# Moving the PSUM copies of a selective scan's front work from VectorE to ScalarE, with a new order for the convolution and the SiLU

## The chip, the cores and the metric

The kernel runs on one core of one Trainium2 chip. A core has five engines that run side by side and meet only at semaphores: TensorE (PE in the profile, with PEld for its weight loads), VectorE (DVE), ScalarE (ACT), GpSimd (POOL) and SyncE (SP), which here only issues DMAs. Each engine takes its instructions strictly in the order in which they are written. The metric is the device time of one execution in microseconds (us); lower is better.

## The reference, cut to what matters

The whole block is a bidirectional Mamba layer (selective state-space scan), then a transformer layer with a mixture of experts. The change touches only the scan. For each of 2 batches and 2048 tokens, in both directions, it computes:

```python
x_in, z = jnp.split(u @ in_proj_w.T, 2, axis=-1)          # 512 channels
xc   = silu(causal_conv4(x_in, conv_w) + conv_b)
dt, Bm, Cm = jnp.split(xc @ xp_w.T, [64, 80], axis=-1)    # 16 states
dt   = softplus(dt @ dt_w.T + dt_b)
dA   = exp(dt[:, :, None] * A)                            # per step of time
h    = dA * h + (dt * xc)[:, :, None] * Bm[:, None, :]
y    = einsum('bdn,bn->bd', h, Cm) + D * xc
```

## The kernel before, in words

The program runs in stages, one after the other. The scan stage works through 16 units: 2 batches, 4 chunks of 512 tokens, 2 directions. A unit f has 64 steps j = 4n + m: 16 states n, and for each of them 4 blocks m of 128 channels. For one state of a unit the engines do this:

- ScalarE spreads the row of B over dt*x transposed (`spread_b`, L561, four instructions of 128x512, written to dBxT) and takes the exponential for the decay (`decay`, L556, four instructions, written to dA).
- TensorE transposes dBxT back into one of three PSUM banks (`inject`, L813, tile bx), one step at a time, and adds the products with C of eight steps earlier to an accumulator in PSUM (`add`, L823, tile acc).
- VectorE runs the recurrence of a step (`scan`, L721, 128x512, out of bx and dA into hh).
- GpSimd multiplies hh by the row of C, two blocks at a time (L507, tile hC), and saves the last column as state (L505).

dA has two buffers, so that `decay` of state n waits for the scans of state n-2. The banks of bx let `inject` run up to three steps ahead of the scans. The last injection of a unit, step 63, uses the bank of step 61, so it waits for that scan; and `spread_b` for the first state of the next unit waits for all 64 injections.

Beside its own steps, each unit prepares others, which is called the front work. It all passes through one PSUM bank, fr. TensorE fills the bank with a "group", another engine empties it and counts `fr_out`, and only then may TensorE fill it again. There are 14 groups to a unit, in this order, and each is an instruction at a fixed step of TensorE's program:

- the projection of unit f+1 (`proj`, L771, in four parts at steps 7 to 10), which needs the SiLU of that unit; ScalarE copies it out (L526);
- B transposed (step 15), copied out by ScalarE (L530);
- four groups of dt for unit f+1 (`dt_of`, L785, steps 18, 21, 24, 27): VectorE reads each for a relu (L692), then ScalarE for an absolute value (L538);
- four groups of the convolution for unit f+2 (`conv`, L762, steps 29, 33, 38, 43), which VectorE copies out with the bias added (`conv_out`, L686, tile xc);
- four groups of dt*x transposed for unit f+1 (`turn_dtx`, L793, steps 49, 51, 53, 55), which VectorE copies out (`turned_out`, L697, tile dtxT).

Between these come the softplus on ScalarE (L543, L548, L552: exponential, one plus, logarithm, each 128x2048), GpSimd (L483) and VectorE (L668, L674), the product dt*x on VectorE (`times_x`, L679), and the SiLU of unit f+2 on ScalarE (`silu`, L518 with its own table load, L519 with the load that brings back the table of exponential and logarithm). ScalarE also empties the accumulator of the unit before (`evacuate`, L570, at n = 2); the first `add` of a unit, at step 11, waits for it.

ScalarE's program of a unit is a loop over n: `spread_b` for state n+1, then what `middle(n)` lists, then `decay` for state n+1, then what `tail(n)` lists. VectorE's is a loop over the steps with the front work behind given steps. SyncE issues the loads: the rows of C in four groups of four states (`load_c`, L439) and, four DMAs for each block m, the inputs of the convolution (`load_x`, L430, two buffers xs).

Of the kernel before, what the change touches and what calls it, by code (L numbers as in the profile page):

```python
# [17 lines left out]
ALU = mybir.AluOpType  # L18
# [325 lines left out]
def scan_channels(nc, k, xin, crows, y, convw, convb, xpw, dtw, dtb, alog, dskip):  # L344

    with Stage(nc, "scan") as s:
# [41 lines left out]

        FR_PROJ, FR_BT, FR_DT, FR_NEXT, FR_TURN, FR_ALL = 0, 1, 2, 6, 10, 14
        FR_BEGIN = 18  # L390

        HELD_HC, HELD_H, HELD_SAVED, HELD_BX = 16, 8, 2, 8
        LAG = 8
        AT_DT, AT_NEXT, AT_TURN, AT_SKIP = (18, 21, 24, 27), (29, 33, 38, 43), (49, 51, 53, 55), (14, 16, 19, 22)

# [25 lines left out]
        def _(sp):  # L421
# [32 lines left out]
            with sp.Fori(0, B) as b:  # L454
                for c in range(NC):
                    for d in range(2):
                        f = (b * NC + c) * 2 + d
                        first = f * FR_ALL + FR_BEGIN
                        nb, nc_ = (b, c + 1) if c + 1 < NC else (1 - b, 0)
                        store_c(f, d)  # L460
                        sp.wait_ge(stored_c, f * 16 + 16)
                        for g in range(2):
                            load_c(f, d, g)
                        sp.wait_ge(fr_mm, first)
                        hold(sp, k)
                        for m in range(2):
                            load_x(nb, nc_, d, m)
                        load_c(f, d, 2)
                        for m in range(2, DT):
                            sp.wait_ge(fr_mm, first + FR_NEXT + m - 1)  # L470
                            hold(sp, k)
                            load_x(nb, nc_, d, m)
                        load_c(f, d, 3)

# [38 lines left out]
        @block.scalar  # L513
        def _(act):
            def silu(d, f, group):

                act.wait_ge(fr_out, group + 1)
                act.activation(xc[d][:, :, :], xc[d][:, :, :], ACT.Silu).then_inc(silu_ok, 1)  # L518
                act.preload_act_table_set(EXP_AND_LN)  # L519
# [13 lines left out]
            def dt_out(d, f, m, group):  # L533
                if m == 0 and not (isinstance(f, int) and f == 0):

                    act.wait_ge(dt_ok, f)
                act.wait_ge(relu_ok, f * DT + m + 1)
                act.activation(ee[:, m, :], fr[:, :], ACT.Abs, bias=db[:, d, m:m + 1]).then_inc(fr_out, 1)  # L538

            def front_exp(f, group):  # L540
# [35 lines left out]
            act.wait_ge(a_raw, 1)  # L576
            act.activation(an[:, :, :, :], an[:, :, :, :], ACT.Exp).then_inc(a_raw, 1)
            silu(0, 0, 3)
            proj_out(0, 4)
# [5 lines left out]
            front_log(0)  # L585
            silu(1, 1, 17)
            act.wait_ge(a_ready, 1)
# [6 lines left out]
            def unit(b, c, d, f):  # L594
                o, g, first = 1 - d, f + 1, f * FR_ALL + FR_BEGIN

                def middle(n):
# [13 lines left out]
                    if n == 9:  # L611
                        front_log(g)

                def tail(n):
                    if n == 3:
                        store(f)
                    if n == 4:
                        dt_out(o, g, 0, first + FR_DT)
                    if n == 6:
                        dt_out(o, g, 3, first + FR_DT + 3)  # L620
                    if n == 12:
                        silu(d, f + 2, first + FR_NEXT + 3)

# [21 lines left out]
        def _(dve):  # L645
# [34 lines left out]

            def conv_out(d, f, m, group):
                if m == 0 and not (isinstance(f, int) and f < 2):
                    dve.wait_ge(skip_ok, f - 1)
                    dve.wait_ge(front_ok, f - 1)
                dve.wait_ge(fr_mm, group + 1)
                dve.tensor_scalar(xc[d][:, m, :], fr[:, :], cb[:, d, m:m + 1], None, ALU.add).then_inc(fr_out, 1)  # L686

            def relu(d, f, m, group):
# [5 lines left out]

            def turned_out(d, j, group):
                dve.wait_ge(fr_mm, group + 1)
                dve.tensor_copy(dtxT[d][:, j, :], fr[:, :]).then_inc(fr_out, 1)  # L697

            for m in range(DT):
                conv_out(0, 0, m, m)  # L700
            for m in range(DT):
# [3 lines left out]
            times_x(0, 0)  # L705
            for j in range(JT):
                turned_out(0, j, 10 + j)
            for m in range(DT):
                conv_out(1, 1, m, 14 + m)

            def scan(d, f, n, m):
# [12 lines left out]
            def unit(b, c, d, f):  # L724
# [3 lines left out]
                for n in range(NS):  # L728
                    for m in range(DT):
                        scan(d, f, n, m)  # L730
                        at = n * DT + m
                        if at in AT_DT:
                            i = AT_DT.index(at)
                            relu(o, g, i, first + FR_DT + i)
                        if at in AT_NEXT:
                            i = AT_NEXT.index(at)
                            conv_out(d, f + 2, i, first + FR_NEXT + i)
                        if at in AT_TURN:
                            i = AT_TURN.index(at)
                            turned_out(o, i, first + FR_TURN + i)  # L740
                    if n == 8:
# [9 lines left out]
        def _(pe):  # L751
# [88 lines left out]
            def unit(b, c, d, f):  # L840
                o, g, first = 1 - d, f + 1, f * FR_ALL + FR_BEGIN
                for j in range(SUB):
# [10 lines left out]
                    if j in AT_TURN:  # L853
                        t = AT_TURN.index(j)
                        turn_dtx(g, t, first + FR_TURN + t)
                    inject(d, f, j)
                    for a in adds.get(j, []):
# [1452 lines left out]
```

## Time and profile before

| | |
|---|---|
| median of 3 runs | 4528.11 us (4522.4 to 4532.35) |
| the profiled execution's own time | 4532.35 us |
| its span in the trace | 4530.8 us |
| scans, first to last start | 256.5 to 1943.4 us |
| busy: PE, DVE, ACT, POOL | 78%, 65%, 58%, 39% of the span |

The busy shares are averages over all stages, and the scan stage is some 1690 us of the span. What an instruction is worth there has to be read inside a unit. The unit used below is the one whose first `spread_b` starts at 1096.54 us; the next unit's starts at 1202.39 us. Times in the rows are in us from the start of the span.

In a timeline row the columns are start, duration, engine, line, operation, output and inputs, the count of merged instructions, and in square brackets how long the engine was idle before, with the engine that ended the wait. A row with "x4" or "x8" covers that many instructions back to back. They overlap by about 0.1 us, so the next start, and not the duration, gives their pace.

### The profile page before, as it was taken

What the parts mean: (1) busy time and instruction counts of PE and PEld (TensorE: products, weight loads), DVE (VectorE), ACT (ScalarE), POOL (GpSimd) and SP (SyncE); (2) the same over time, 40 slices, a digit from 0 to 9 for tenths busy, and PEclk for the clock granted to TensorE, in tenths of its full rate; (3) what the DMA queues carried; (4) which work ended last, traced back from release to release, by engine and by line L of the source; (5) the groups of instructions that cost most, each with busy time, mean ns of one, the idle gap of its engine ahead of it and who ended that gap; (6) DMA issues with size and microseconds to landing.
All of it is one profiled execution on the core that took longest, in us unless ns stands there. A gap on an engine that the chain in (4) does not pass through costs nothing. (4 is left out here: it accounts for less than half of the span.)

```text
span 4530.8 us, 69527 instructions
## 1 busy us (share of the span) xinstructions
PE 3530.7 (78%) x20742; PEld 2164.3 (48%) x20742; DVE 2943.0 (65%) x4398; ACT 2645.4 (58%) x4174; POOL 1752.8 (39%) x1132
## 2 busy tenths in 40 slices
PE   8478778887878777847776888888888884599990
PEld 4156666666666666635551222222222223366660
DVE  4279888888888889846675666666666665311105
ACT  3278888888888889836561555555555550111110
POOL 0068888888888888833341000000000002200006
PEclk9689999999999999978885999999999996799995
DMA  6543333333333333335542010000101004322105
GB/s 204 132 105 92 85 87 103 93 93 95 85 85 98 91 94 85 84 133 197 178 168 82 25 27 24 25 24 21 27 24 27 25 11 141 102 77 76 66 29 185
DMA packets 183442, 385.72 MB, mean 85 GB/s; under 512 B 21763, under 2 KB 96630, under 8 KB 168624
## 3 DMA queue, kind: packets, MB, share of 16 engines
q1 hardware_dynamic: 129360, 285.61, 22.0%
q10 hardware_dynamic: 39760, 51.81, 3.3%
q0 software_dynamic: 13968, 43.97, 2.9%
q8 instruction: 174, 2.85, 0.3%
q14 instruction: 180, 1.47, 0.1%
HBM read 272.97 MB, written 110.91 MB: 85 GB/s over the span
## 5 line engine op out<-in xcount | busy, mean ns | idle before, releaser
L721 DVE TENSOR_TENSOR_SCAN scan_hh<-scan_dA,scan_state,scan_bx 128x512 f32<-128x512 f32 x1024 | 1252.9, 1265 | 186.7 <-PE scan_bx L813 150.1
L507 POOL TENSOR_TENSOR scan_hC<-scan_hh,scan_cbc 128x1024 f32<-128x1024 f32 x512 | 1275.0, 2500 | 175.0 <-PE scan_acc L823 88.3
L1459 DVE TENSOR_REDUCE attend_mx<-attend_s 128x1 f32<-128x512 f32 (+1 forms) x1360 | 780.9, 608 | 347.6 <-PE attend_s L1589 225.4
L813 PE MATMUL scan_bx<-kept_ident,scan_dBxT 128*128 128x128 f32 x4096 | 676.6, 292 | 185.2 <-DVE scan_hh L721 119.8
L823 PE MATMUL scan_acc<-kept_ident,scan_hC 128*128 128x128 f32 x4128 | 661.1, 288 | 82.8 <-POOL scan_hC L507 59.8
L561 ACT ACTIVATE scan_dBxT<-scan_dtxT,scan_bt 128x512 f32<-128x512 f32 x1028 | 655.7, 711 | 80.6 <-PE scan_bx L813 80.4
L813 PEld LDWEIGHTS scan_bx<-kept_ident,scan_dBxT 128*128 128x128 f32 x4096 | 504.9, 150 | 367.3 <-DVE scan_hh L721 255.6
L556 ACT ACTIVATE scan_dA<-scan_dt,scan_an 128x512 f32<-128x512 f32 x1028 | 660.8, 712 | 32.0 <-DVE scan_hh L721 32.0
L1553 ACT ACTIVATE attend_full<-attend_s 128x1024 f32<-128x1024 f32 x384 | 391.9, 1025 | 334.8 <-PE attend_s L1616 330.8
L1589 PE MATMUL attend_s<-attend_kt,attend_qt 96*128 96x512 bf16 (+1 forms) x1360 | 482.8, 373 | 130.9 <-DVE attend_mx L1459 74.8
L823 PEld LDWEIGHTS scan_acc<-kept_ident,scan_hC 128*128 128x128 f32 x4128 | 519.6, 150 | 102.0 <-POOL scan_hC L507 75.2
L1437 POOL DMA_DIRECT2D scratch_attnT<-attend_out x16 | 7.9, 496 | 1327.1 <-DVE attend_out L1493 1327.1
L1589 PEld LDWEIGHTS attend_s<-attend_kt,attend_qt 96*128 96x128 bf16 x1360 | 129.4, 97 | 626.7 <-DVE attend_mx L1459 517.5
L1616 PE MATMUL attend_s<-attend_qt,attend_kt 99*128 99x512 bf16 (+3 forms) x1284 | 363.5, 355 | 0.0
L2074 DVE TENSOR_TENSOR experts_yt<-experts_py,experts_b2t 128x256 f32<-128x256 f32 x64 | 27.2, 425 | 423.2 <-PE experts_py L2121 423.2
L1557 ACT ACTIVATE attend_diag<-attend_s 128x512 f32<-128x512 f32 (+3 forms) x512 | 192.7, 440 | 183.4 <-PE attend_s L1619 180.5
L2088 ACT ACTIVATE experts_hid<-experts_ph,experts_b1t 128x512 f32<-128x512 f32 x128 | 87.5, 687 | 249.8 <-PE experts_ph L2112 249.7
L2112 PE MATMUL experts_ph<-experts_xT,experts_w1t 128*128 128x512 f32 x512 | 222.9, 595 | 12.6 <-DVE experts_xT L2069 10.9
L2121 PE MATMUL experts_py<-experts_w2t,experts_hid 128*128 128x256 f32 x1024 | 222.3, 379 | 0.0
L2121 PEld LDWEIGHTS experts_py<-experts_w2t,experts_hid 128*128 128x128 f32 x1024 | 194.6, 190 | 29.9 <-issue 3.8
L1634 PE MATMUL attend_pv<-attend_full,attend_vs 128*32 128x512 f32 x1536 | 206.3, 609 | 0.0
L2053 POOL DMA_DIRECT2D scratch_exp_out<-experts_yt x16 | 12.2, 760 | 484.9 <-DVE experts_yt L2074 484.9
(219 smaller groups left out, 4554.9 us busy)
## 6 DMA issues: line engine op xcount, KB each, us to landing
scan_xs<-scratch_xin SPq DMA_DIRECT2D x288, 256.0 KB, 6.2
scan_cbc<-scratch_crows SPq DMA_DIRECT2D x64, 1024.0 KB, 4.8
scratch_qk<-mix_heads ACTq DMA_DIRECT2D x64, 384.0 KB, 10.1
scratch_y<-scan_uu ACTq DMA_DIRECT2D x17, 1024.0 KB
attend_qt<-scratch_qk SPq DMA_DIRECT2D x34, 384.0 KB, 3.7
attend_kt<-scratch_qk SPq DMA_DIRECT2D x34, 384.0 KB, 4.4
mix_yf<-scratch_y SPq DMA_DIRECT2D x10, 1024.0 KB, 9.0
mix_yb<-scratch_y SPq DMA_DIRECT2D x10, 1024.0 KB, 12.5
```

The costliest lines, as they stand in the source:

```text
L507: pool.tensor_tensor(hC[n % 2][:, ms, :], h[:, ms, :], rows.unsqueeze(1).broadcast_to([P, 2, C]), ALU.mult).then_inc(hc_ok, 1)
L556: act.activation(dA[n % 2][:, m, :], dt[d][:, m, :], ACT.Exp, scale=an[:, d, m, n:n + 1]).then_inc(da_ok, 1)
L561: last = act.activation(dBxT[turned_slot(n)][:, j, :], dtxT[d][:, j, :], ACT.Copy, scale=bt[d][:, j, NS + n:NS + n + 1])
L721: dve.tensor_tensor_scan(hh[n % 2][:, m, r], dA[n % 2][:, m, r], bx[bank(j)][:, r], state[:, d, n, m:m + 1], ALU.mult, ALU.add).then_inc(h ...
L813: last = pe.transpose(bx[bank(j)][:, t * P:(t + 1) * P], dBxT[turned_slot(n)][:, t, m * P:(m + 1) * P], k["ident"][:, :])
L823: last = pe.matmul(acc[:, j, m * P:(m + 1) * P], hC[n % 2][:, m, j * P:(j + 1) * P], k["ident"][:, :], start=a == 0, stop=False, is_transp ...
L1459: dve.tensor_reduce(mx[:, t, c:c + 1], s1[v % 2][:, 0:w], AX_X, ALU.max).then_inc(s1_read, 1)
L1553: last = act.activation(buf[:, 2 * half:2 * half + 2, :], s2[st % 2][:, :, :], ACT.Exp)
L1589: last = pe.matmul(s1[v % 2][:, 0:w], qt[j1][0:STACK, t * P:(t + 1) * P], kt_[j1][0:STACK, c * C:c * C + w], start=True, stop=c < t // JT)
L1616: last = pe.matmul(s2[st % 2][:, r, o:], kt_[j][:, kt * P:(kt + 1) * P], qt[j][:, qc * C + o:(qc + 1) * C], start=True, stop=quad < qc)
L2112: last = pe.matmul(ph[q % 2][:, :], w1t[i][:, m, f * P:(f + 1) * P], xT[:, m, ch * C:(ch + 1) * C], start=m == 0, stop=m == KD - 1)
L2121: last = pe.matmul(py[j % 2][:, :], hid[ch][:, f, (j % JT) * P:(j % JT + 1) * P], w2t[i][:, f, :], start=f == 0, stop=f == FT - 1)
```

## The change

VectorE loses `conv_out` and `turned_out`; ScalarE gets both, as activations with the functions Identity and Copy. The convolution's first three groups move to steps 30, 36 and 41. The fourth moves behind the four `turn_dtx` groups, to step 58 (`AT_LAST`, group `FR_LAST`), so that in a unit the turned groups have the numbers 9 to 12 and it has 13. The SiLU of unit f+1 ran at n = 12 of unit f-1, more than 50 steps ahead of the projection that reads it; now it runs in `tail(0)` of unit f, behind the decays for state 1, and the projection reads it from step 7 on. SyncE issues the fourth load of C rows before the loads of blocks 2 and 3 of the convolution's input, and not after them.

```diff
-        FR_PROJ, FR_BT, FR_DT, FR_NEXT, FR_TURN, FR_ALL = 0, 1, 2, 6, 10, 14
+        FR_PROJ, FR_BT, FR_DT, FR_NEXT, FR_TURN, FR_LAST, FR_ALL = 0, 1, 2, 6, 9, 13, 14
-        AT_DT, AT_NEXT, AT_TURN, AT_SKIP = (18, 21, 24, 27), (29, 33, 38, 43), (49, 51, 53, 55), (14, 16, 19, 22)
+        AT_DT, AT_NEXT, AT_TURN, AT_LAST, AT_SKIP = (18, 21, 24, 27), (30, 36, 41), (49, 51, 53, 55), 58, (14, 16, 19, 22)
@@ sync
-                        load_c(f, d, 2)
+                        for g in range(2, 4):
+                            load_c(f, d, g)
                         for m in range(2, DT):
                             sp.wait_ge(fr_mm, first + FR_NEXT + m - 1)
                             hold(sp, k)
                             load_x(nb, nc_, d, m)
-                        load_c(f, d, 3)
@@ scalar
+            def conv_out(d, f, m, group):
+                if m == 0 and not (isinstance(f, int) and f < 2):
+                    act.wait_ge(skip_ok, f - 1)
+                    act.wait_ge(front_ok, f - 1)
+                act.wait_ge(fr_mm, group + 1)
+                act.activation(xc[d][:, m, :], fr[:, :], ACT.Identity, bias=cb[:, d, m:m + 1]).then_inc(fr_out, 1)
+            def turned_out(d, j, group):
+                act.wait_ge(fr_mm, group + 1)
+                act.activation(dtxT[d][:, j, :], fr[:, :], ACT.Copy).then_inc(fr_out, 1)
...
-            silu(1, 1, 17)
+            for j in range(JT):
+                turned_out(0, j, 10 + j)
+            for m in range(DT):
+                conv_out(1, 1, m, 14 + m)
...
                 def middle(n):
+                    if n == 11:
+                        conv_out(d, f + 2, 2, first + FR_NEXT + 2)
+                    if n in (13, 14):
+                        turned_out(o, 2 * n - 25, first + FR_TURN + 2 * n - 25)
+                    if n == 15:
+                        conv_out(d, f + 2, 3, first + FR_LAST)
                 def tail(n):
+                    if n == 0:
+                        silu(o, g, first - 1)
+                    if n in (8, 9):
+                        conv_out(d, f + 2, n - 8, first + FR_NEXT + n - 8)
+                    if n in (12, 13):
+                        turned_out(o, 2 * n - 24, first + FR_TURN + 2 * n - 24)
-                    if n == 12:
-                        silu(d, f + 2, first + FR_NEXT + 3)
@@ vector
-                        if at in AT_NEXT:
-                            i = AT_NEXT.index(at)
-                            conv_out(d, f + 2, i, first + FR_NEXT + i)
-                        if at in AT_TURN:
-                            i = AT_TURN.index(at)
-                            turned_out(o, i, first + FR_TURN + i)
@@ tensor
+                    if j == AT_LAST:
+                        conv(d, first + FR_LAST, f + 2, 3)
```

In the program as it is built, ScalarE's queue at the start of the first unit holds, before the change, the last decays for state 1 and right behind them the spreading for state 2 (L561, into dBxT2):

```order
 L556 ACTIVATE scan_dA1<-scan_dt0,scan_an 128x512
 L629 REGISTER_ALU
 L561 ACTIVATE scan_dBxT2<-scan_dtxT0,scan_bt0 128x512 x4
 L555 ISA
 L556 ACTIVATE scan_dA0<-scan_dt0,scan_an 128x512
```

and after it (the spreading is L573 there, the decay L568):

```order
 L568 ACTIVATE scan_dA1<-scan_dt0,scan_an 128x512
 L525 ISA
 L526 ACT_TABLE_LOAD
 L526 ACTIVATE scan_xc1<-scan_xc1 128x2048
 L527 ACT_TABLE_LOAD
 L656 REGISTER_ALU
 L573 ACTIVATE scan_dBxT2<-scan_dtxT0,scan_bt0 128x512 x4
 L567 ISA
 L568 ACTIVATE scan_dA0<-scan_dt0,scan_an 128x512
```

Two table loads and a SiLU of 128x2048 now stand between them.

On the same engine, at n = 8 of a unit, this now stands between the last decay for state 9 and the spreading for state 10; before the change the two were neighbours:

```order
 L568 ACTIVATE scan_dA1<-scan_dt0,scan_an 128x512
 L520 REGISTER_ALU
 L521 ACTIVATE scan_xc0<-scan_fr,scan_cb 128x512
 L656 REGISTER_ALU
 L573 ACTIVATE scan_dBxT1<-scan_dtxT0,scan_bt0 128x512 x4
 L564 ACTIVATE scan_dtx<-scan_uu 128x2048
```

The L521 row is the copy of the convolution's first group, which frees the bank fr. On TensorE the second group of the convolution (L765, before the change L762 at step 33) comes between the addition at step 35 and the injection of step 36:

```order
 L826 MATMUL scan_acc<-kept_ident,scan_hC 128x128 x4
 L763 REGISTER_ALU
 L765 MATMUL scan_fr<-scan_xs,scan_taps 32x512 x4
 L813 REGISTER_ALU
 L814 REGISTER_ALU
 L816 MATMUL scan_bx<-kept_ident,scan_dBxT 128x128 x4
```

Since TensorE works in order, the injection of step 36 waits until the bank has been freed by that L521.

## Rows read from the trace of the kernel before

**Rows 1.** Busy time of each engine in one whole unit, then stretches of it.
```profile
core 0: us, PE busy (x) PEld busy (x) DVE busy (x) ACT busy (x) POOL busy (x), PEclk, DMA share, GB/s
1096.54:1202.39 105.85, 84.88 (x614) 69.84 (x613) 94.28 (x80) 94.27 (x143) 88.33 (x51) 0.92 0.33 91
1096.54:1128.50 31.96, 26.85 (x190) 22.97 (x189) 23.98 (x21) 31.96 (x52) 25.87 (x17) 0.89 0.54 143
1145.40:1159.40 14.00, 11.82 (x98) 8.51 (x99) 12.78 (x12) 14.00 (x20) 10.99 (x5) 1.00 0.70 151
```

**Rows 2.** Groups in 250 to 2050 us: busy, mean ns, then idle before, by releaser.
```profile
L686 DVE TENSOR_SCALAR scan_xc<-scan_fr,scan_cb 128x512 f32<-128x512 f32 x64 | 46.4, 724 | 0.0
L538 ACT ACTIVATE scan_ee<-scan_fr,scan_db 128x512 f32<-128x512 f32 x64 | 43.7, 683 | 71.3 <-DVE scan_dt L692 71.3
```

**Rows 3.** Timeline of ScalarE in the unit.
```profile
1096.54 2.56 ACT L561 ACTIVATE scan_dBxT<-scan_dtxT,scan_bt 128x512 f32<-128x512 f32 x4 [4.64 <-PE scan_bx L813]
1099.00 2.54 ACT L556 ACTIVATE scan_dA<-scan_dt,scan_an 128x512 f32<-128x512 f32 x4
...
1125.80 0.27 ACT L530 ACTIVATE scan_bt<-scan_fr 128x128 f32<-128x128 f32 x1
...
1144.75 0.69 ACT L538 ACTIVATE scan_ee<-scan_fr,scan_db 128x512 f32<-128x512 f32 x1 [1.59 <-DVE scan_dt L692]
...
1158.83 2.55 ACT L561 ACTIVATE scan_dBxT<-scan_dtxT,scan_bt 128x512 f32<-128x512 f32 x4
...
1182.79 1.28 ACT L518 ACT_TABLE_LOAD   x1
...
1187.31 2.56 ACT L561 ACTIVATE scan_dBxT<-scan_dtxT,scan_bt 128x512 f32<-128x512 f32 x4
```

**Rows 4.** Timeline of VectorE in the unit; the L721 rows are scans.
```profile
1101.86 2.45 DVE L721 TENSOR_TENSOR_SCAN scan_hh<-scan_dA,scan_state,scan_bx 128x512 f32<-128x512 f32 x2 [3.73 <-ACT scan_dA L556]
...
1127.96 1.28 DVE L721 TENSOR_TENSOR_SCAN scan_hh<-scan_dA,scan_state,scan_bx 128x512 f32<-128x512 f32 x1 [1.86 <-ACT scan_dA L556]
...
1158.91 3.61 DVE L721 TENSOR_TENSOR_SCAN scan_hh<-scan_dA,scan_state,scan_bx 128x512 f32<-128x512 f32 x3
...
1177.23 5.96 DVE L721 TENSOR_TENSOR_SCAN scan_hh<-scan_dA,scan_state,scan_bx 128x512 f32<-128x512 f32 x5
...
1194.51 9.47 DVE L721 TENSOR_TENSOR_SCAN scan_hh<-scan_dA,scan_state,scan_bx 128x512 f32<-128x512 f32 x8
```

**Rows 5.** Timeline of TensorE: before dt, a convolution group, and after an idle time.
```profile
1126.12 1.12 PE L785 MATMUL scan_fr<-scan_pr,scan_wrk 64*128 64x512 f32 x2 [0.91 <-ACT scan_bt L530]
...
1150.13 1.06 PE L762 MATMUL scan_fr<-scan_xs,scan_taps 128*32 128x512 f32 x8
1151.13 0.66 PE L813 MATMUL scan_bx<-kept_ident,scan_dBxT 128*128 128x128 f32 x4
...
1153.37 0.60 PE L823 MATMUL scan_acc<-kept_ident,scan_hC 128*128 128x128 f32 x4
...
1178.56 1.11 PE L813 MATMUL scan_bx<-kept_ident,scan_dBxT 128*128 128x128 f32 x4 [4.56 <-DVE scan_hh L721]
```

**Rows 6.** Granted clock of TensorE (ninth column) in 2 us pieces after that idle time.
```profile
1178.00:1180.00 2.00, 1.45 (x7) 1.45 (x8) 2.00 (x3) 1.01 (x2) 1.84 (x2) 0.50 0.00 0
...
1182.00:1184.00 2.00, 2.00 (x16) 2.00 (x15) 1.61 (x3) 1.93 (x2) 2.00 (x3) 0.75 0.02 4
```

**Rows 7.** SyncE's queue: the loads of x, then the fourth load of C rows.
```profile
1146.82 6.46 SPq L430 DMA_DIRECT2D scan_xs<-scratch_xin  x8
1161.23 0.35 SPq L439 DMA_DIRECT2D scan_cbc<-scratch_crows  x1
```

**Rows 8.** Landing time of x's DMAs in 1096 to 1206 us.
```profile
DMA to landing us min/median/max: 3.7/6.1/9.5
```

**Rows 9.** ScalarE ahead of the first unit.
```profile
246.74 1.91 ACT L518 ACTIVATE scan_xc<-scan_xc 128x2048 f32<-128x2048 f32 x1 [30.68 <-DVE scan_xc L686]
...
249.96 2.56 ACT L556 ACTIVATE scan_dA<-scan_dt,scan_an 128x512 f32<-128x512 f32 x4
```

More of the change, by code:

```diff
@@ L577, in _ @@
             act.activation(an[:, :, :, :], an[:, :, :, :], ACT.Exp).then_inc(a_raw, 1)
+            for m in range(DT):
+                conv_out(0, 0, m, m)
             silu(0, 0, 3)
@@ L585, in _ @@
             front_log(0)
-            silu(1, 1, 17)
+            for j in range(JT):
+                turned_out(0, j, 10 + j)
+            for m in range(DT):
+                conv_out(1, 1, m, 14 + m)
             act.wait_ge(a_ready, 1)
@@ L679, in times_x @@
                 dve.tensor_tensor(dtx[:, :, :], dt[d][:, :, :], xc[d][:, :, :], ALU.mult).then_inc(front_ok, 1)
[L681 to L686, printed above, removed]
             def relu(d, f, m, group):
@@ L693, in relu @@
                                   ).then_inc(relu_ok, 1)
[L695 to L700, printed above, removed]
             for m in range(DT):
@@ L705, in _ @@
             times_x(0, 0)
[L706 to L709, printed above, removed]
             def scan(d, f, n, m):
```

## The prediction

> **What bounds the kernel now.** I read the busy time of one unit first. In 105.85 us VectorE and ScalarE are busy for the same 94.3 us, GpSimd for 88.3, TensorE for 84.9 [rows 1]. No engine is full, and two are equally near to it, so the totals decide nothing: each stretch has to be asked which queue it follows. The idle times of ScalarE answer that. They are 4.64 us ahead of the first spreading [rows 3] and 71.3 us over the stage, 4.5 us a unit, ahead of the absolute values of dt, where ScalarE waits for VectorE's relu [rows 2]; the rest is small and lies behind step 44. In between there are two stretches without any gap: from the first spreading at 1096.54 to 1128.50, 31.96 us busy in 31.96, and from 1145.40 to 1159.40, 14.00 in 14.00 [rows 1].
>
> The first of these carries the path. ScalarE's copy of B transposed starts at 1125.80 [rows 3]; TensorE, which had waited 0.91 us for it, starts the first dt group at 1126.12 [rows 5]; that group stands ahead of the injection of step 18, and scan 18 starts at 1127.96 after 1.86 us of idle time [rows 4]. So from the first spreading to scan 18 the length of the unit is the length of ScalarE's queue, and whatever is put into it there is paid in full. What VectorE has in that stretch is slack.
>
> **Part 1, the SiLU in tail(0).** Before, the table load, the SiLU and the second load start at 1182.79 and the next spreading at 1187.31 [rows 3]: 4.52 us, behind step 44, where ScalarE is ahead and idles 4.64 us soon after. So its old place was free and leaving it brings nothing. The new place is inside the stretch without a gap: +4.52 us. `conv_out` of block 3 now also stands there, behind the first spreading. Its nearest row is the absolute value of dt, the same bank, shape and a bias by pointer: 0.69 us [rows 3], about 0.6 with the overlap. Together **+5.1 us** at scan 18. The projection's wait for the SiLU lies within this: the SiLU ends some 13.6 us after the first spreading starts, about 1.5 us late for step 7, but scan 8 waits longer, for the spreading behind the second load, and the bank of accumulations waits for an evacuation that is 5.1 us later too. GpSimd is set back with them.
>
> Can something later take these 5.1 us back? The relu waits do not: there ScalarE waits for VectorE's relu, which follows scan 18, which is late itself; both engines move together. The 4.64 us at the unit's end neither, since the first spreading waits for injection 63, and this for scan 61.
>
> A rule of the Trainium skill bears on the price. What the rows show is 4.52 us for two table loads of 1.28 us each with a SiLU between, and no gap beside them [rows 3]. The page "ScalarE: Activation LUTs", section "What ACT_TABLE_LOAD costs", adds about 1.38 us of drain to every switch of the set; by that the part would be an estimated 2.8 us dearer a unit, 44 us in all. The trace does not agree with it here, and the sum goes by the row.
>
> **Part 2, the copies from fr, steps 28 to 63.** VectorE's copy with bias takes 724 ns, ScalarE's read of the same bank with bias 683 [rows 2], so ScalarE is no worse at one. The same page's rules for kernel authors give additions to VectorE; for this shape, float32 out of PSUM, the trace does not agree.
>
> VectorE loses four copies of about 0.65 us and four of about 0.7: 5.4 us a unit. But fr is now freed at ScalarE's place in its queue. ScalarE has no gap from the last absolute value, at 1144.75, on; the decays for state 9 end at 1158.83 [rows 1, 3]. `conv_out` of block 0 then ends at 1159.4. TensorE may only then start the second convolution, which stands ahead of injection 36. At full clock that is 1.00 us, and 0.66 for the injection [rows 5]: scan 36 starts at 1161.2 instead of 1158.91 [rows 4], 2.3 us late. TensorE will have idled from 1153.97 [rows 5] to 1159.5, 5.5 us. After an idle time of 4.56 us [rows 5] its granted clock was 0.50 for some 4 us, the lower level of 1.2 GHz, and an injection took 1.11 us [rows 5, 6]. I take this for likely: +1.0 for the convolution, +0.45 and +0.5 for the next two injections, 1.9 us.
>
> From scan 36 to scan 44 it was 18.32 us (1158.91 to 1177.23, [rows 4]); without two copies of 0.65 it is 17.0. So scan 44 starts at 1178.2 (full clock) or 1180.1 (half). From there to the last scan's end it was 26.75 us (to 1194.51 + 9.47, [rows 4]). The four copies go, -2.8. A new wait comes at step 58: the spreading for state 15 waits for injection 55, then follow on ScalarE 2.45 us of spreading and 0.5 of the fourth turned copy, and on TensorE 1.0 of convolution and 0.5 to 0.7 of injection 58, 4.8 us against 3.5 for the scans 55 to 57 (1.17 each, [rows 4]): +1.3. That makes 25.2, and an end at 1203.4 or 1205.3 against 1203.98. Part 2 is thus worth between -0.6 and +1.3 us a unit. I take **+1.0**, near the half clock. The freed 5.4 us of VectorE are eaten by waits for ScalarE.
>
> **Part 3, what the rows bound only.** The load of C rows was issued at 1161.23, when GpSimd had gone through state 7 [rows 7], and now stands ahead of x's loads, which were issued from 1146.82. The x of the convolution at step 41 then is issued from 1161.6, four DMAs in 3.2 us (half of 6.46, [rows 7]), and lands 3.7 to 9.5 us after issue, median 6.1 [rows 8]: 1171 by the median, 1174.3 at the latest. It is wanted at about 1170.5, so the wait is 0 to 3.8 us, by the median 0.5 at most. A second bound: TensorE idles some 2.6 us ahead of the first additions, since the evacuation is late. If the half clock follows, it loses up to 2.1 us of work, of which its 0.91 us of idle time [rows 5] take the first part: 0 to 1.2. Together I take **+0.4**.
>
> **Part 4, ahead of the first unit.** The SiLU of unit 1 and its table load leave the path: from 246.74 to 249.96 [rows 9], **-3.2 us once**. The moved copies wait for TensorE there on either engine: 0.
>
> The sum: 16 x (5.1 + 1.0 + 0.4) - 3.2 = +101 us. On the profiled execution (4532.35 us, 1.55 us around its span) this is 4633; the median of the runs is 4.2 us lower, 4528.11, so I predict **4629 us**, slower by 2.2%. By the lower bounds, 16 x 4.5 - 3.2 = +69, 4597; by the upper ones, 16 x (5.1 + 1.3 + 2.3) - 3.2 = +136, 4664.
>
> **The rivals.**
> *VectorE is the bound and its relief shows.* Nothing waits for ScalarE, and 5.4 us a unit fall away: -87 us, 4441. It would need a lead of ScalarE over the scans of more than 5.1 us at step 8. For it: VectorE's busy time is as high as ScalarE's [rows 1]. Against it: ScalarE's 31.96 us without a gap, and scan 18's idle time. It decides from the point where the stretch up to scan 18 does not grow.
> *The delay of part 1 is taken back at dt.* ScalarE waits 4.5 us a unit for the relus; if the scans 18 to 27 were not tied to scan 18's delay, only 0.6 + 1.0 would be left: +22, 4550. For it, the idle time is there. Against it, its releaser is VectorE itself.
> *The x load is late.* The convolution at step 41 waits for its DMA by the longest landing, 3.8 us: 16 x (6.1 + 3.8) - 3.2 = +155, 4683. For it: C's load of 1 MB is just ahead in the queue. Against it: the median landing.
>
> **How the numbers follow.** The forecast has a chance of 0.72, the late x load 0.13, the delay taken back 0.10, VectorE as the bound 0.05. The range for 8 in 10 takes the forecast's own bounds and a part of the late load: 4585 to 4674. A measurement of this kernel tells a change of over 0.2%, 9 us, from none: slower 0.92, within 0.2% 0.02, faster 0.06 (with a little for an error that I do not see).
>
> **What would show it.** In the changed kernel's trace ScalarE should be busy without a gap for some 37 us from the first spreading of a unit, with the table loads about 10.4 us into it, and scan 8 should have an idle time of near 3 us. Scan 18 should start 36.5 us after the first spreading (31.4 before). Scan 36 should wait for injection 36, and this for ScalarE's copy, with TensorE's clock at 0.50 there. Scan 58 should have an idle time of about 1 us. Units should be 112 us long. The prediction is wrong if scan 18 does not move, and its size is wrong if steps 28 to 63 take less than 0.6 us less or more than 1.3 us more than before.

## The result, and the profile after

The changed kernel takes 4646.39 us by the median of 4 runs (4637.85 to 4652.92); the kernel before, timed beside it, takes 4530.23. The ratio is 1.0254 with a 95% interval of 1.0226 to 1.0283. The prediction said 4629, 17 us too low, inside its range. The execution that the profiler recorded is shorter than all four timed ones, 4628.16 us. So the trace accounts for 95.8 us of the 116 us between the medians; where the other 20 us are, no trace here shows.

| | before | after |
|---|---|---|
| profiled execution, us | 4532.35 | 4628.16 |
| scans, first to last start, us | 256.5 to 1943.4 | 251.8 to 2046.9 |
| from there to the end of the span, us | 2587.4 | 2579.7 |
| busy: PE, DVE, ACT, POOL | 78%, 65%, 58%, 39% | 77%, 61%, 59%, 38% |

The scan stage grew from 1686.9 to 1795.1 us: 108.2 us, 6.8 a unit (6.5 predicted). It starts 4.7 us earlier, and the stages behind it, whose code is the same, were 7.7 us shorter in this execution: 108.2 - 4.7 - 7.7 = 95.8.

The unit that answers to the one of before starts at 1144.74 and the next at 1257.99. These are its busy times, with the columns of [rows 1]; the last row is a stretch inside it:

```profile
core 0: us, PE busy (x) PEld busy (x) DVE busy (x) ACT busy (x) POOL busy (x), PEclk, DMA share, GB/s
1144.74:1181.75 37.01, 28.87 (x185) 24.17 (x184) 23.63 (x20) 36.95 (x56) 24.59 (x17) 0.86 0.43 117
1144.74:1257.99 113.25, 88.24 (x614) 73.65 (x613) 87.30 (x72) 98.85 (x150) 88.18 (x51) 0.86 0.31 85
1213.30:1216.30 3.00, 2.96 (x13) 1.30 (x14) 0.00 (x0) 3.00 (x5) 3.00 (x2) 0.50 0.24 41
```

The unit takes 113.25 us and not 105.85. VectorE's work fell by 7.0 us and the unit grew by 7.4. Up to scan 18 ScalarE is busy for 36.95 us of 37.01, as it was for 31.96 of 31.96 [rows 1]. ScalarE's timeline shows what was put in:

```profile
1144.74 2.56 ACT L573 ACTIVATE scan_dBxT<-scan_dtxT,scan_bt 128x512 f32<-128x512 f32 x4 [4.92 <-PE scan_bx L816]
1147.21 0.67 ACT L521 ACTIVATE scan_xc<-scan_fr,scan_cb 128x512 f32<-128x512 f32 x1
...
1155.26 1.28 ACT L526 ACT_TABLE_LOAD   x1
1156.55 1.91 ACT L526 ACTIVATE scan_xc<-scan_xc 128x2048 f32<-128x2048 f32 x1
1158.48 1.28 ACT L527 ACT_TABLE_LOAD   x1
1159.77 2.56 ACT L573 ACTIVATE scan_dBxT<-scan_dtxT,scan_bt 128x512 f32<-128x512 f32 x4
...
1179.23 0.27 ACT L538 ACTIVATE scan_bt<-scan_fr 128x128 f32<-128x128 f32 x1
```

From 1155.26 to 1159.77 the loads and the SiLU take 4.51 us, as in the old place (4.52, [rows 3]). The copy of B transposed starts 34.49 us into the unit, 29.26 before.

VectorE's timeline, for [rows 4]:

```profile
1161.59 1.28 DVE L730 TENSOR_TENSOR_SCAN scan_hh<-scan_dA,scan_state,scan_bx 128x512 f32<-128x512 f32 x1 [3.00 <-PE scan_bx L816]
...
1181.78 1.28 DVE L730 TENSOR_TENSOR_SCAN scan_hh<-scan_dA,scan_state,scan_bx 128x512 f32<-128x512 f32 x1 [0.88 <-PE scan_bx L816]
...
1216.54 4.79 DVE L730 TENSOR_TENSOR_SCAN scan_hh<-scan_dA,scan_state,scan_bx 128x512 f32<-128x512 f32 x4 [3.95 <-PE scan_bx L816]
1221.25 2.96 DVE L701 SCALAR_TENSOR_TENSOR scan_dt<-scan_dtx,scan_ee 128x2048 f32<-128x2048 f32 x1
...
1228.15 1.28 DVE L730 TENSOR_TENSOR_SCAN scan_hh<-scan_dA,scan_state,scan_bx 128x512 f32<-128x512 f32 x1 [2.75 <-PE scan_bx L816]
...
1232.32 2.27 DVE L706 TENSOR_TENSOR scan_dtx<-scan_dt,scan_xc 128x2048 f32<-128x2048 f32 x1
1234.50 16.75 DVE L730 TENSOR_TENSOR_SCAN scan_hh<-scan_dA,scan_state,scan_bx 128x512 f32<-128x512 f32 x14
1252.46 7.13 DVE L730 TENSOR_TENSOR_SCAN scan_hh<-scan_dA,scan_state,scan_bx 128x512 f32<-128x512 f32 x6 [1.21 <-PE scan_bx L816]
```

These are scans 7, 18, 36, 41, 44 and 58. Scan 18 is at 37.04 us of the unit (31.42 before), scan 36 at 71.80 (62.37), scan 44 at 89.76 (80.69), the last scan's end at 114.84 (107.44). So 5.6 us are lost by scan 18 and 3.8 more by scan 36; from 36 to 44 there is a gain of 0.4 and from 44 on one of 1.7: +7.4. The mean over the stage is 6.8 a unit, so this unit lies somewhat above it.

On TensorE both new waits stand ahead of a convolution group:

```profile
1213.34 1.94 PE L765 MATMUL scan_fr<-scan_xs,scan_taps 128*32 128x512 f32 x8 [6.55 <-ACT scan_xc L521]
1215.20 1.12 PE L816 MATMUL scan_bx<-kept_ident,scan_dBxT 128*128 128x128 f32 x4
...
1225.13 1.94 PE L765 MATMUL scan_fr<-scan_xs,scan_taps 128*32 128x512 f32 x8 [4.78 <-DMA scan_xs<-scratch_xin]
```

The first is the wait for ScalarE's copy; the group then takes 1.94 us against 1.06, and the injection 1.12 against 0.66 [rows 5]. The granted clock was 0.50 there (last window row above), the lower level of 1.2 GHz. The second wait, at step 41, is for x from DRAM. SyncE's queue shows why:

```profile
1180.96 34.37 SPq L439 DMA_DIRECT2D scan_cbc<-scratch_crows  x2
1215.66 4.97 SPq L430 DMA_DIRECT2D scan_xs<-scratch_xin  x8
```

The two loads of C rows span 34.37 us, since the fourth waits until GpSimd has gone through state 7. The x of step 41 is issued only then, at 1215.66, and x's DMAs now land as follows (3.7/6.1/9.5 before, [rows 8]):

```profile
DMA to landing us min/median/max: 5.8/8.4/10.3
```

The groups over 250 to 2150 us, for [rows 2] and for what the prediction had not foreseen, the softplus (L701) and the product dt*x (L706) on VectorE:

```profile
L730 DVE TENSOR_TENSOR_SCAN scan_hh<-scan_dA,scan_state,scan_bx 128x512 f32<-128x512 f32 x1024 | 1247.9, 1265 | 413.6 <-PE scan_bx L816 351.6 <-ACT scan_dA L568 51.9 <-POOL scan_state L490 3.9
L765 PE MATMUL scan_fr<-scan_xs,scan_taps 128*32 128x512 f32 x512 | 91.1, 792 | 192.5 <-ACT scan_xc L521 104.5 <-DMA scan_xs<-scratch_xin 68.5 <-ACT scan_dtxT L550 15.2
L521 ACT ACTIVATE scan_xc<-scan_fr,scan_cb 128x512 f32<-128x512 f32 x64 | 43.1, 673 | 0.2
L701 DVE SCALAR_TENSOR_TENSOR scan_dt<-scan_dtx,scan_ee 128x2048 f32<-128x2048 f32 x16 | 43.1, 2694 | 0.0
L706 DVE TENSOR_TENSOR scan_dtx<-scan_dt,scan_xc 128x2048 f32<-128x2048 f32 x16 | 36.4, 2277 | 0.0
```

The scans wait 413.6 us, and before 186.7. TensorE waits 104.5 us ahead of the convolution for ScalarE and 68.5 for DMAs.

### The profile page after: what moved, and what is told of

Read it like the earlier page. It is cut to its first block and busy times, and to the rows that moved or that the text cites. A ratio compares the mean times of both kernels' runs of the same rounds, so it can differ in the third digit from the quotient of the medians.

```text
span 4626.6 us, 69508 instructions
## 1 busy us (share of the span) xinstructions
PE 3557.3 (77%) x20742; PEld 2201.9 (48%) x20742; DVE 2819.4 (61%) x4258; ACT 2720.9 (59%) x4311; POOL 1749.6 (38%) x1132
## 5 line engine op out<-in xcount | busy, mean ns | idle before, releaser
L730 DVE TENSOR_TENSOR_SCAN scan_hh<-scan_dA,scan_state,scan_bx 128x512 f32<-128x512 f32 x1024 | 1247.9, 1265 | 413.6 <-PE scan_bx L816 351.6
L507 POOL TENSOR_TENSOR scan_hC<-scan_hh,scan_cbc 128x1024 f32<-128x1024 f32 x512 | 1207.7, 2370 | 237.4 <-DVE scan_hh L730 137.2
L816 PE MATMUL scan_bx<-kept_ident,scan_dBxT 128*128 128x128 f32 x4096 | 692.8, 297 | 104.6 <-DVE scan_hh L730 55.1
L573 ACT ACTIVATE scan_dBxT<-scan_dtxT,scan_bt 128x512 f32<-128x512 f32 x1028 | 655.8, 712 | 97.8 <-PE scan_bx L816 97.7
L826 PE MATMUL scan_acc<-kept_ident,scan_hC 128*128 128x128 f32 x4128 | 671.8, 292 | 43.1 <-ACT scan_uu L582 41.8
L568 ACT ACTIVATE scan_dA<-scan_dt,scan_an 128x512 f32<-128x512 f32 x1028 | 665.7, 714 | 50.6 <-DVE scan_hh L730 50.6
L816 PEld LDWEIGHTS scan_bx<-kept_ident,scan_dBxT 128*128 128x128 f32 x4096 | 525.5, 154 | 297.4 <-DVE scan_hh L730 154.2
L826 PEld LDWEIGHTS scan_acc<-kept_ident,scan_hC 128*128 128x128 f32 x4128 | 538.8, 153 | 47.2 <-ACT scan_uu L582 45.5
L765 PE MATMUL scan_fr<-scan_xs,scan_taps 128*32 128x512 f32 x576 | 106.6, 822 | 239.9 <-ACT scan_xc L521 106.2
```

What stands on the lines that cost most here:

```text
L507: pool.tensor_tensor(hC[n % 2][:, ms, :], h[:, ms, :], rows.unsqueeze(1).broadcast_to([P, 2, C]), ALU.mult).then_inc(hc_ok, 1)
L568: act.activation(dA[n % 2][:, m, :], dt[d][:, m, :], ACT.Exp, scale=an[:, d, m, n:n + 1]).then_inc(da_ok, 1)
L573: last = act.activation(dBxT[turned_slot(n)][:, j, :], dtxT[d][:, j, :], ACT.Copy, scale=bt[d][:, j, NS + n:NS + n + 1])
L730: dve.tensor_tensor_scan(hh[n % 2][:, m, r], dA[n % 2][:, m, r], bx[bank(j)][:, r], state[:, d, n, m:m + 1], ALU.mult, ALU.add).then_inc(h ...
L816: last = pe.transpose(bx[bank(j)][:, t * P:(t + 1) * P], dBxT[turned_slot(n)][:, t, m * P:(m + 1) * P], k["ident"][:, :])
L826: last = pe.matmul(acc[:, j, m * P:(m + 1) * P], hC[n % 2][:, m, j * P:(j + 1) * P], k["ident"][:, :], start=a == 0, stop=False, is_transp ...
```

## The experiments

Each is timed beside the kernel before. "Stage" is the time from the first to the last scan's start: 1686.9 us before the change, 1795.1 after.

| kernel | median us | ratio (95%) | stage us |
|---|---|---|---|
| silu_alone | 4600.22 | 1.0134 (1.0081 to 1.0187) | 1770.3 |
| old_load_order | 4599.05 | 1.0141 (1.0084 to 1.0197) | 1747.5 |
| conv_at_39 | 4648.58 | 1.0242 (1.0188 to 1.0295) | 1802.8 |
| silu_at_end | 4568.74 | 1.0079 (1.0055 to 1.0103) | 1723.5 |
| order_and_conv39 | 4585.62 | 1.0115 (1.0094 to 1.0137) | 1746.9 |
| order_and_silu | 4515.36 | 0.9963 (0.9948 to 0.9978) | 1666.3 |
| all_three | 4503.77 | 0.9943 (0.9921 to 0.9965) | 1660.3 |
| clock_filler | 4591.23 | 1.0136 (1.0113 to 1.0158) | 1746.2 |
| clock_filler_six | 4590.51 | 1.0121 (1.0105 to 1.0137) | 1750.4 |
| turned_on_vector | 4530.87 | 0.9986 (0.9969 to 1.0003) | 1679.2 |
| gpsimd_short | 4503.09 | 0.9914 (0.9885 to 0.9943) | 1645.2 |

### The SiLU alone, in the kernel before

```diff
-            silu(1, 1, 17)
...
+                    if n == 0:
+                        silu(o, g, first - 1)
...
-                    if n == 12:
-                        silu(d, f + 2, first + FR_NEXT + 3)
```

> The kernel before with one edit: the SiLU of unit f+1 runs in tail(0) of unit f, as in the changed kernel; all copies stay on VectorE, steps and loads stay. Theory A (the stretch up to scan 18 follows ScalarE's queue, so 4.5 us there are paid in full, plus some 0.4 for TensorE's lower clock): 16 x 4.9 - 3.2 = +75 us, 4605. Rival B (the loss comes from the copies and their place, the SiLU is hidden wherever it is): no change, 4530.

Measured: +69 us by the medians (75 expected), and in its trace the same unit reads:

```profile
1126.33:1163.40 37.07, 28.25 (x194) 23.83 (x193) 24.75 (x21) 36.59 (x55) 26.19 (x17) 0.91 0.47 129
1126.33:1236.57 110.24, 84.28 (x614) 68.87 (x613) 94.54 (x80) 94.52 (x142) 88.31 (x51) 0.94 0.32 88
```

The unit grew by 4.4 us with nearly the same busy times on all engines: an instruction that was free behind step 44 is paid for almost in full ahead of scan 18. Over the whole stage it is 83.4 us, 5.2 a unit; the first scan starts 9.2 us earlier there (247.4 against 256.5 us), and this execution was the longest of its four, 4611.85 us. Part 1 stands.

### C's fourth load back in its old place

```diff
-                        for g in range(2, 4):
-                            load_c(f, d, g)
+                        load_c(f, d, 2)
                         for m in range(2, DT):
...
                             load_x(nb, nc_, d, m)
+                        load_c(f, d, 3)
```

> The changed kernel with the fourth load of C rows behind the loads of x again. Theory A (injection 41 waits for x of the convolution at step 41, 2.75 + 0.51 us of idle time at scans 41 and 42 in the changed kernel): the unit loses 3.3 us, -52 us, 4594. Rival B (the convolution at step 41 would be held just as long by the bank fr, which ScalarE frees late): no change, 4646.

Measured: 47 us less than the changed kernel (52 expected), 47.6 in the stage. The convolution's wait for a DMA is gone from its row, and in the unit that answers to that of before (first spreading at 1123.07, the next at 1233.05) x's DMAs land sooner again, by a median of 6.4 us for 8.4:

```profile
L765 PE MATMUL scan_fr<-scan_xs,scan_taps 128*32 128x512 f32 x512 | 82.1, 719 | 128.3 <-ACT scan_xc L521 106.3 <-ACT scan_dtxT L550 15.2 <-ACT scan_ee L546 6.6
DMA to landing us min/median/max: 3.3/6.4/10.2
```

The order of the loads costs 3 us a unit: in the changed kernel TensorE waited for this DMA 16 times in the 16 units, so the late x was a fact in every unit and not a rare case.

### The second convolution group at step 39

```diff
-        AT_DT, AT_NEXT, AT_TURN, AT_LAST, AT_SKIP = (18, 21, 24, 27), (30, 36, 41), (49, 51, 53, 55), 58, (14, 16, 19, 22)
+        AT_DT, AT_NEXT, AT_TURN, AT_LAST, AT_SKIP = (18, 21, 24, 27), (30, 39, 41), (49, 51, 53, 55), 58, (14, 16, 19, 22)
```

> The changed kernel with the second convolution at step 39 and not 36; loads as changed. Theory A (scan 36 comes 4 us earlier, but scan 41 is held by x's load, which does not move, so VectorE waits there instead): -10 to 0 us, 4641. Rival B (the wait at step 36 is the whole cost and what comes behind follows it): 16 x 4.0 = -63, 4583.

Measured: 4648.58 us, no change against 4646.39. The waits moved from one releaser to the other (DMA 83.2 us, 68.5 before the edit), and the softplus on VectorE went from 2694 to 3603 ns. So the step of that group is not the limit while x is late.

### The fourth copy and the SiLU at the unit's end

```diff
+            silu(1, 1, 17)
...
-                    if n == 15:
-                        conv_out(d, f + 2, 3, first + FR_LAST)
                 def tail(n):
-                    if n == 0:
-                        silu(o, g, first - 1)
...
+                    if n == 14:
+                        conv_out(d, f + 2, 3, first + FR_LAST)
+                        silu(d, f + 2, first + FR_LAST)
```

> The changed kernel with the SiLU of unit f+2 and the copy of the last convolution group in tail(14), where ScalarE idles 4.9 us ahead of the first spreading of the next unit. Theory A (5.1 us of queue in the stretch up to scan 18 go, 0.4 of clock with them, and the end hides them): 16 x 5.5 = -88, +3 for the first SiLU back ahead of unit 0, 4561. Rival B (the end of the unit cannot hide 5.1 us, since the last decays end late): the gain of the one place is lost at the other, 4640.

Measured: 78 us less than the changed kernel (85 expected), 71.6 in the stage, and the 4.92 us that ScalarE idled ahead of the first spreading are filled. The same place appears in the trace of all_three below.

### Load order and step 39 together

> The changed kernel with both: C's fourth load behind x's loads as before, and the second convolution at step 39. Theory A (two waits in series, at steps 36 and 41, each hid the other's cure): the move of the convolution, worth nothing alone, is now worth the 4.0 us of idle time at scan 36, less some for VectorE's softplus overlapping GpSimd again: 16 x 3.5 = -56 on old_load_order, 4543. Rival B (the wait at step 36 is hidden anyway by the wait for the logarithm or for the copy of the second group): 4599.

Measured: 4585.62 us, 43 more than the 4543 expected. That is 13 less than old_load_order by the medians, but the intervals of the two ratios overlap, and the stage is as long as there (1746.9 us against 1747.5). So no gain is shown. The timeline of VectorE tells where it went:

```profile
1192.52 3.62 DVE L730 TENSOR_TENSOR_SCAN scan_hh<-scan_dA,scan_state,scan_bx 128x512 f32<-128x512 f32 x3 [0.18 <-ACT scan_dA L568]
1197.04 1.28 DVE L730 TENSOR_TENSOR_SCAN scan_hh<-scan_dA,scan_state,scan_bx 128x512 f32<-128x512 f32 x1 [0.90 <-PE scan_bx L816]
1198.23 3.41 DVE L701 SCALAR_TENSOR_TENSOR scan_dt<-scan_dtx,scan_ee 128x2048 f32<-128x2048 f32 x1
...
1217.26 2.45 DVE L730 TENSOR_TENSOR_SCAN scan_hh<-scan_dA,scan_state,scan_bx 128x512 f32<-128x512 f32 x2 [0.49 <-PE scan_bx L816]
```

Scan 36 is at 68.0 us of its unit and not at 71.8: the wait for the first copy is gone, with its half clock. But scan 39 waits 0.90, the softplus takes 3.41 us (2.63 in the same unit of old_load_order), and scans 51, 53, 55 and 58 wait 0.49, 0.48, 0.48 and 1.25 us for groups that ScalarE frees. Its queue has no gap from the last absolute value of dt to step 55, so time won at step 36 is asked back behind it: this unit is 109.03 us against 109.98, and the stage as a whole not shorter.

### Both edits with the SiLU at the end

> The changed kernel with C's fourth load last and the SiLU with the last convolution copy in tail(14); the second convolution stays at step 36. Theory A (x's load costs 3.3 us a unit, the SiLU's place 5.3, and the two are independent): 4646 - 47 - 78 = 4521, about the kernel before. Rival B (with the SiLU gone from the start, GpSimd or the C rows' load fall behind, and one of the two gains is lost): 4560 or more.

> The changed kernel with the copies on ScalarE kept and all three mended: C's fourth load last, the second convolution at step 39, the SiLU and the last convolution copy in tail(14). Theory A (the parts add, since each is on the path in a stretch of its own): 4543 - 78 = 4465, below the 4530 of the kernel before. Rival B (ScalarE, with some 99 us of work in a unit of 102, is the bound by now): not under 4510.

The first has the old load order and silu_at_end's edit, the second step 39 as well.

Measured: order_and_silu takes 4515.36 us (4521 expected). Against the changed kernel the load order saved 47 us, the SiLU's place 78, and both together 131 (in the stage 48, 72 and 129): the two costs add. all_three takes 4503.77, 0.6% less than the kernel before, and it is the fastest complete kernel of this study. ScalarE's timeline at a unit's end in all_three:

```profile
1180.32 2.56 ACT L573 ACTIVATE scan_dBxT<-scan_dtxT,scan_bt 128x512 f32<-128x512 f32 x4 [1.19 <-PE scan_bx L816]
...
1185.72 0.67 ACT L521 ACTIVATE scan_xc<-scan_fr,scan_cb 128x512 f32<-128x512 f32 x1
1186.41 1.28 ACT L526 ACT_TABLE_LOAD   x1
1187.70 1.92 ACT L526 ACTIVATE scan_xc<-scan_xc 128x2048 f32<-128x2048 f32 x1
1189.64 1.28 ACT L527 ACT_TABLE_LOAD   x1
1190.93 2.56 ACT L573 ACTIVATE scan_dBxT<-scan_dtxT,scan_bt 128x512 f32<-128x512 f32 x4
```

The SiLU ends where ScalarE had waited for injection 63, and the spreading behind it starts without a wait. The 4465 us expected did not come, as little as in order_and_conv39. The intervals of order_and_silu and all_three overlap, and their stages differ by 6.0 us, 0.4 a unit. Step 39 wins the 3.96 us that scan 36 waits in order_and_silu, but softplus and dt*x take 1.1 us longer together (3564 and 2621 ns for 2711 and 2413), scan 39 waits 0.90 us, and scans 51, 53 and 55 wait 0.43, 0.48 and 0.48: an estimated 3.4 us taken back.

### Repeated transposes ahead of the convolution of step 36

Built on old_load_order. The transposes of injection 36 are issued 10 times (clock_filler) or 6 times (clock_filler_six) ahead of the convolution's wait, so that TensorE idles less before it. `fill`, a new function, has an injection's two waits and its transposes.

```diff
+                    if j == 36:
+                        fill(d, f, j, 10)
                     if j in AT_NEXT:
```

> old_load_order with ten more copies of injection 36 (the same transposes into the same bank) ahead of the second convolution's wait, so that TensorE works through its idle time of over 6 us; nothing else changes. Theory A (TensorE's lower clock there makes the convolution take 1.9 for 1.0 us and the injection 1.1 for 0.66): the granted clock stays near 1.00, scan 36 starts 1.4 us earlier, 16 x 1.4 = -22, 4577. Rival B (the clock is hidden, or the fillers run on past the copy's end and cost as much): 4590 to 4610.

> clock_filler with six repeats in place of ten, since ten ended at 1190.84, 1.4 us after ScalarE's copy had freed the bank at 1189.46. Six take some 4.4 us and end in time. Theory A (the lower clock costs 1.4 us at scan 36): the convolution takes about 1.0 us and scan 36 waits 2.6 us and not 3.95; up to -22 us on old_load_order, 4577. Rival B (the wait at scan 36 shortens, but the unit's end follows ScalarE's queue, as in order_and_conv39): 4590 to 4599 with the shorter wait seen in the trace.

Measured: ten overran. They ran from 1184.66 to 1190.84, past the release of the bank at 1189.46; the convolution then took 1.07 us instead of 1.94, and scan 36 still waited 3.96 us. Of six, TensorE's timeline shows:

```profile
1185.23 2.83 PE L826 MATMUL scan_bx<-kept_ident,scan_dBxT 128*128 128x128 f32 x24 [1.70 <-ACT scan_dBxT L573]
1190.08 1.23 PE L765 MATMUL scan_fr<-scan_xs,scan_taps 128*32 128x512 f32 x8 [2.01 <-ACT scan_xc L521]
1191.24 1.12 PE L816 MATMUL scan_bx<-kept_ident,scan_dBxT 128*128 128x128 f32 x4
```

The convolution takes 1.23 us for 1.94, and scan 36 waits 3.25 for 3.95. Yet the stage is no shorter (1750.4 against 1747.5), the 9 us by the medians lie within the intervals, and the softplus behind scan 39 went from 2670 to 3885 ns in the mean. So the half clock does cost the 0.7 us at this convolution, and something on VectorE takes them back. What that is, the last experiment asks.

### The turned copies back on VectorE, in all_three

```diff
-                    if n in (13, 14):
-                        turned_out(o, 2 * n - 25, first + FR_TURN + 2 * n - 25)
...
-                    if n in (12, 13):
-                        turned_out(o, 2 * n - 24, first + FR_TURN + 2 * n - 24)
@@ vector
...
+                        if at in AT_TURN:
+                            i = AT_TURN.index(at)
+                            turned_out(o, i, first + FR_TURN + i)
```

> all_three with the four turned copies back on VectorE; the convolution's copies stay on ScalarE. Theory A (in all_three VectorE waits 2.6 us a unit behind steps 50 to 58 for groups that ScalarE frees, and the copies cost it 2.8 us): no change within 8 us, 4504. Rival B (ScalarE's queue bounds the unit from step 39 on, and 1.9 us less of it shorten the unit by as much): 4475. Rival C (VectorE is the bound, and the copies come on top): 16 x 2.8 = +45, 4549.

Measured: 4530.87 us, which is between theory A's 4504 and rival C's 4549 and fits neither. It is 27 more than all_three by the medians, 18.9 in the stage, and the same as before within 0.2%. So having the four turned copies on ScalarE is worth 1.2 us a unit by the stages, 1.7 by the medians; on VectorE they are 2.7 us of work. They were the good part of the change. The convolution's four copies, which this kernel still has on ScalarE, with their new steps, bring nothing that shows; no run moves them alone.

### GpSimd's products cut short, in the kernel before

For states 8 to 11, where softplus and dt*x run on VectorE, GpSimd multiplies only 8 of 512 columns; the other products are left out.

```diff
-                                pool.tensor_tensor(hC[n % 2][:, ms, :], h[:, ms, :],
-                                                   rows.unsqueeze(1).broadcast_to([P, 2, C]), ALU.mult
+                                cs = slice(0, 8) if 8 <= n < 12 else slice(0, C)
+                                wide = 8 if 8 <= n < 12 else C
+                                pool.tensor_tensor(hC[n % 2][:, ms, cs], h[:, ms, cs],
+                                                   rows[:, cs].unsqueeze(1).broadcast_to([P, 2, wide]), ALU.mult
```

> The kernel before, in which GpSimd's products with C for the states 8 to 11 take 8 columns of each block's 512; the rest of these products is left out. Everything else, waits too, stays. In the changed kernel VectorE's softplus (128x2048) takes 2.69 us in the mean and the product dt*x 2.28, in the kernel before 3.88 and 3.89. Theory A (they share something with GpSimd's long products and run at 2.3 us when GpSimd does nothing beside them): both rows fall to about 2.3 us, the unit shortens by up to 3.1 us, -50 us, 4482, less what waits for ScalarE then. Rival B (the 3.9 us come from other traffic, as ScalarE's or TensorE's reads): both stay near 3.9 us, and the time stays within 10 us of 4532.

Measured: 31 us less than before, and 50 expected at most; the stage is 41.7 us shorter. The groups of softplus and dt*x in gpsimd_short:

```profile
L676 DVE SCALAR_TENSOR_TENSOR scan_dt<-scan_dtx,scan_ee 128x2048 f32<-128x2048 f32 x16 | 36.2, 2264 | 0.0
L681 DVE TENSOR_TENSOR scan_dtx<-scan_dt,scan_xc 128x2048 f32<-128x2048 f32 x16 | 36.5, 2279 | 0.0
```

and the same two in the kernel before:

```profile
L674 DVE SCALAR_TENSOR_TENSOR scan_dt<-scan_dtx,scan_ee 128x2048 f32<-128x2048 f32 x16 | 62.1, 3884 | 0.0
L679 DVE TENSOR_TENSOR scan_dtx<-scan_dt,scan_xc 128x2048 f32<-128x2048 f32 x16 | 62.3, 3892 | 0.0
```

GpSimd's products had made each of them 1.6 us longer. Here is one meeting in the timeline of all engines in the kernel before:

```profile
1163.64 6.73 POOL L507 TENSOR_TENSOR scan_hC<-scan_hh,scan_cbc 128x1024 f32<-128x1024 f32 x2
...
1164.28 3.87 DVE L674 SCALAR_TENSOR_TENSOR scan_dt<-scan_dtx,scan_ee 128x2048 f32<-128x2048 f32 x1
...
1166.05 0.66 PE L823 MATMUL scan_acc<-kept_ident,scan_hC 128*128 128x128 f32 x4 [0.49 <-POOL scan_hC L507]
```

A product alone takes 2.36 us, so the first ends at 1166.0, and TensorE's addition, which waited for it, starts at 1166.05. If VectorE's instruction, issued at 1164.28, took its 2.26 us only from there, it ended at 1168.3; the row has 1168.15. If the second product then ran for its 2.36, it ended at 1170.5; the row has 1170.37. So they took turns, each as a whole instruction. All their inputs lie in SBUF, the memory on the chip beside PSUM. The page "SBUF — State Buffer" of the Trainium skill, section "Who interferes with whom", states this rule: a VectorE instruction with two SBUF inputs and a GpSimd instruction that reads SBUF exclude each other for their whole length, and the order of issue decides who waits. This meeting agrees to 0.15 us. The scans, which read one input from PSUM, took 1262 to 1265 ns in the mean in every kernel.

## Why the prediction came out where it did

**Part 1, the SiLU in the gapless stretch: right.** Predicted +5.1 at scan 18, measured +5.6 in the changed kernel; the SiLU alone gave +4.7 at scan 18 and +4.4 in that unit. ScalarE's share is 5.2 of it (34.49 against 29.26); the rest is behind it on TensorE. It was scan 7, not scan 8, that waited the 3.00 us, and scan 8 waited 0.77. The delay was not taken back at dt: `dt_out` of block 3 starts 5.57 us later than before in its unit (53.78 against 48.21). VectorE was not the bound: with 7.0 us less work on it the unit grew.

**Part 2, steps 28 to 36: right.** From scan 18 to scan 36 the loss is 3.8 us, predicted 2.3 and 1.5 for the half clock (the convolution and the injection of 36). The experiment with six repeats gave 0.7 us of the clock's part back at the convolution.

**Part 2, steps 36 to 44: the term was mis-sized by what it left out.** It took off two copies, 1.3 us, and let all else stand. The trace has 17.96 us from scan 36 to scan 44, for 18.32 before. Of the parts, -1.3 are the copies, -0.9 and -1.6 the softplus and dt*x, which no longer met GpSimd's products as they had, and +3.3 the scans' waits at steps 41 and 42 (2.75 and 0.51): -0.5, measured -0.4. The durations 3884 and 3892 ns were in the trace of before, beside 2267 ns for the same shape at L668; they were taken as fixed, but they depend on when VectorE meets GpSimd. In six of the experiments the softplus went back to over 3.4 us as soon as something ahead of it was made earlier, which gave back part or all of what they won.

**Part 2, from step 44 on: right.** 25.1 us to the last scan's end, predicted 25.2; scan 58 waits 1.21.

**Part 3, the load of x: the step that failed.** The sum held 0 to 3.8 us and took at most 0.5 by the median landing of before. Measured: 3.3 us in this unit (3.27 between it and that of old_load_order) and 3.0 a unit over the stage, so the late load, a rival with a chance of 0.13, was true in this term. Three things made it so. The median landing rose from 6.1 to 8.4 us, with C's fourth load issued just ahead, and was 6.4 with the old order; a landing time is not a constant of a transfer once another one is put before it. The issue waits for GpSimd, which is itself later in the unit: x is issued 70.9 us into it, and C's fourth load, which waits for the same, was issued 64.7 us into it before. And TensorE idled 4.78 us over this wait, so the half clock followed here too, which the sum had only at step 36: 1.94 us for 1.06 and 1.12 for 0.66, an estimated 1.3 of the 3.3 us. In the sum this miss of some +2.9 (+2.6 over the stage) and the unforeseen relief of -2.5 all but cancel, which is why 6.5 a unit came out as 6.8. That is luck: the total is better than its terms. The prediction's own sign of a wrong size did come: from step 28 to the unit's end the cost is 1.8 us in this unit (7.4 - 5.6), beyond its 1.3.

The second bound of this part, the clock ahead of the first additions, has its idle time and its slow group, the additions of two steps, which took 1.09 us before:

```profile
1169.10 1.97 PE L826 MATMUL scan_acc<-kept_ident,scan_hC 128*128 128x128 f32 x8 [2.66 <-ACT scan_uu L582]
```

Its cost is within the 0.4 us that scan 18 has beyond ScalarE's 5.2.

**Part 4: right in kind.** The first scan is 4.7 us earlier, predicted 3.2. The eight copies on ScalarE, 0.60 and 0.69 us for 0.69 and 0.75 on VectorE, brought 0.6 of the rest, where the prediction had put 0. The other 0.9 are a dt group ahead of them, which took 1.12 us in this trace and 2.07 in that of before; why, no run shows.

**The total.** 16 x 6.8 - 4.7 = +104 in the scan stage, +101 predicted. The later stages of the profiled execution took 7.7 us off it. The timed runs are higher than that, and why stays open.

## What to carry to other kernels

Look for the stretches in which an in-order engine has no gap, and price a moved instruction by the stretch that it enters, not by the engine's total: 4.5 us of SiLU were free in one place and cost 70 us in another, while moving four copies off VectorE bought some 20 to 27 us once ScalarE's queue was put right. A DMA that is moved ahead of another brings its own wait with it, and changes the other's landing. And when an instruction of one shape has two durations in a trace (2.27 and 3.9 us here), find out whom it meets before its duration is carried into a sum.

## What the runs showed of the hardware

- VectorE's 128x2048 operations with two SBUF inputs take 2.26 us alone and 3.9 beside GpSimd's products. The loss goes both ways: GpSimd's copy of 4 columns (L505), on average 317 ns before, takes 562 in the changed kernel. There one of them takes 2.25 us beside the softplus of 1221.25, in the timeline of GpSimd:

```profile
1222.02 2.25 POOL L505 COPY scan_state<-scan_hh 128x4 f32<-128x4 f32 x1
```

- For float32 out of PSUM, 128x512, ScalarE's Identity with bias takes 673 ns for VectorE's 724, and its Copy 578 for 666.
- TensorE's granted clock was 0.50 behind idle times of 6.55 and 4.78 us, and a convolution group took 1.94 us instead of 1.06.
